# A decoder layer: router logits carried as eight extra columns of x instead of transposed rows multiplied by the gate in every pair

**Profile.** The page is one execution under the profiler, slowest core; times in us unless marked ns, Lnnn a source line. Parts: engine busy times, 40 slices in busy tenths (PEclk is TensorE's granted clock), DMA queues, the critical chain, the costliest instruction groups (busy, mean ns, idle before and its releaser), DMA issues. The chain is left out here.

```text
span 1646.9 us, 40014 instructions
## 1 busy us (share of the span) xinstructions
PE 1541.1 (94%) x12564; PEld 1402.8 (85%) x12565; DVE 1139.6 (69%) x2708; ACT 939.4 (57%) x2280; POOL 823.0 (50%) x760
## 2 busy tenths in 40 slices
PE   4789999999999999799999999999899889999995
PEld 3689999999999999689998989988888768888884
DVE  4877777877777777577777777778877674333453
ACT  3567777777777777344444444444356666654442
POOL 2578888887888887322222222222155663722221
PEclk8799999999999999799999999999999899999998
DMA  6111111111111112120000000000011432422453
GB/s 193 52 63 46 45 45 45 52 60 45 45 45 45 45 45 75 33 84 8 7 6 6 13 6 6 6 6 8 7 40 40 138 105 75 130 67 66 152 169 126
DMA packets 67669, 92.72 MB, mean 56 GB/s; under 512 B 7818, under 2 KB 56334, under 8 KB 67600
## 3 DMA queue, kind: packets, MB, share of 16 engines
q1 hardware_dynamic: 57904, 72.55, 14.6%
q0 software_dynamic: 6816, 16.86, 2.9%
q10 hardware_dynamic: 2880, 2.43, 0.4%
HBM read 59.67 MB, written 33.97 MB: 57 GB/s over the span
## 5 line engine op out<-in xcount | busy, mean ns | idle before, releaser
L1774 POOL TENSOR_TENSOR p<-p,rden 128x512 f32<-128x512 f32 x128 | 131.2, 1046 | 365.4 <-DVE rden L1628 365.3
L1114 POOL TENSOR_TENSOR t<-t 128x384 f32<-128x384 f32 x128 | 154.2, 1214 | 48.3 <-DVE t L921 48.2
L2140 DVE TENSOR_TENSOR hT_lo<-ring,hT_hi 128x512 fp32r<-128x512 f32 x78 | 53.9, 691 | 161.6 <-ACT hT_hi L2052 158.3
L2218 POOL DMA_INDIRECT ys_dram<-y_out,idx_at x78 | 77.8, 997 | 170.7 <-ACT y_out L2064 159.1
L667 PE MATMUL ring<-wa_lo,xT_hi 128*128 128x384 f32 (+2 forms) x320 | 125.6, 393 | 19.4 <-ACT qkT L819 13.9
L699 PEld LDWEIGHTS ring<-v,aT 128*128 128x128 f32 x1024 | 124.7, 194 | 2.1 <-DVE yT_lo L944 1.1
L699 PE MATMUL ring<-v,aT 128*128 128x65 f32 x1024 | 123.3, 274 | 1.2 <-ACT aT L798 0.9
L1517 ACT COPY pT<-ring 128x512 f32<-128x512 f32 x128 | 69.1, 592 | 96.3 <-PE ring L1409 96.2
L1120 POOL TENSOR_TENSOR f_sb<-var_y,pow_half 128x8 f32<-128x8 f32 x64 | 113.2, 1769 | 9.4 <-DVE var_y L951 9.4
L668 PE MATMUL ring<-wa_hi,xT_lo 128*128 128x384 f32 (+2 forms) x320 | 114.8, 359 | 0.0
L669 PE MATMUL ring<-wa_hi,xT_hi 128*128 128x384 f32 (+2 forms) x320 | 114.7, 358 | 0.0
(11 more groups left out here) (249 smaller groups left out, 5359.1 us busy)
## 6 DMA issues: line engine op xcount, KB each, us to landing
gate_all<-gate_dram SPq DMA_DIRECT2D x32, 512.0 KB
in<-xs_dram SPq DMA_DIRECT2D x78, 129.0 KB, 2.1
xs_dram<-zero_row SPq DMA_DIRECT2D x26, 258.0 KB, 4.3
pair<-ys_dram SPq DMA_DIRECT2D x20, 256.0 KB, 3.0
in<-in_ctx SPq DMA_DIRECT2D x16, 256.0 KB, 2.7
w_raw<-in_w SPq DMA_DIRECT2D x8, 512.0 KB, 5.6
x_sb<-in_x SPq DMA_DIRECT2D x1, 3840.0 KB, 19.9
xs_dram<-zero_row SPq DMA_DIRECT2D x26, 129.0 KB, 4.4
```

The source lines that it names most:

```text
L1114: nc.gpsimd.tensor_tensor(t1[j][:], t1[j][:], t2[j][:], ALU.add).then_inc(rope_added, 1)
L1774: nc.gpsimd.tensor_tensor(p_sb[i][:], p_sb[i][:], rden[:, i, :].rearrange("p (h o) -> p h o", o=1).to_broadcast([P, 4, P]), ALU.mult).then ...
```

**Timings so far.**

| What | Before |
|---|---|
| median time of 3 runs (lowest to highest) | 1645.9 us (1643.19 to 1649.18) |
| time of the profiled execution | 1648.62 us |
| its span | 1646.9 us |
| busy share of the span: TensorE matmul, VectorE, ScalarE, GpSimd | 94%, 69%, 57%, 50% |
| self-attention, 100 to 690 us: TensorE, VectorE, GpSimd busy | 574.22, 448.58, 463.03 of 590 us |
| cross-attention, 760 to 1300 us: TensorE, VectorE, GpSimd busy | 528.12, 412.55, 163.40 of 540 us |
| granted clock in both of these stretches | 0.99 |
| passage to the expert stage, 1300 to 1370 us: TensorE, VectorE busy | 54.29, 44.26 of 70 us |
| TensorE waiting for the load of `gate_sb` (once, ending at 687 us) | 4.0 us |
| TensorE waiting for the last logits (once, ending at 1334 us) | 1.6 us |
| ScalarE copy of 512 columns out of the ring (`r_xnT`), mean | 586 ns |
| VectorE making `r_xn`, median of one sequence | 846 ns |

**Task.**

```python
def reference(x, ctx_1024, L0_attn_w_attn, L0_attn_w_proj, L0_attn_ln_w, L0_xattn_w_q, L0_xattn_w_k, L0_xattn_w_v, L0_xattn_w_o, L0_ffn_gate_w, L0_ffn_w1, L0_ffn_w2):
    def _L0_attn_ref(x, w_attn, w_proj, ln_w):
        qkvg = x @ w_attn
        ...
        s = jnp.einsum('bthd,bshd->bhts', q, k) * scale
        logits = DEG * jnp.log(jnp.abs(s) + 1e-30) + log_G[:, :, :, None] - log_G[:, :, None, :]
        ...
        y = (y - mu) / jnp.sqrt(var + 1e-09) * ln_w
        return y.reshape(B, T, hq * d) @ w_proj

    def _L0_xattn_ref(query, key, value, w_q, w_k, w_v, w_o):
        ...
        attn = jax.nn.softmax(scores, axis=-1)
        out = jnp.einsum('bhqk,bhkd->bhqd', attn, v)
        out = out.transpose(0, 2, 1, 3).reshape(B, Q, HEADS * HEAD_DIM)
        return out @ w_o

    def _L0_ffn_ref(x, gate_w, w1, w2):
        router_logits = jnp.einsum('bsd,de->bse', x, gate_w)
        top_logits, top_idx = jax.lax.top_k(router_logits, TOP_K)
        top_w = jax.nn.softmax(top_logits, axis=-1)
        ...
        h = jax.nn.silu(jnp.einsum('bsd,edf->ebsf', x, w1))
        y = jnp.einsum('ebsf,efd->ebsd', h, w2)
        return jnp.einsum('ebsd,bse->bsd', y, combine)
    x = x + _L0_attn_ref(_layernorm(x, axis=-1), L0_attn_w_attn, L0_attn_w_proj, L0_attn_ln_w)
    x = x + _L0_xattn_ref(_layernorm(x, axis=-1), ctx_1024, ctx_1024, L0_xattn_w_q, L0_xattn_w_k, L0_xattn_w_v, L0_xattn_w_o)
    x = x + _L0_ffn_ref(_layernorm(x, axis=-1), L0_ffn_gate_w, L0_ffn_w1, L0_ffn_w2)
    return x
```

**Change tried.** The eight columns of the centred gate (each column of `gate_w` less its mean over the 256 features) join the matrices that make `x`. The input projection of the self-attention gets eight more columns; multiplied by the standard deviation of the row, they give the row of `x` times the centred gate, which is kept behind `x` in `x_sb` (now 264 wide). Both output weights are multiplied once with the centred gate (`RouterColumns`: per weight four jobs of four 128-column transposes, each copied by ScalarE, and two jobs of eight 8-column products, once in turn 1 of the self-attention and once at the start of the cross-attention) and get eight more columns too, so that each addition to `x` adds to these columns as well. The router's logits are then these columns times the reciprocal deviation. The jobs `rT`, `rL`, `lT` and `lL` with their copies go; the counts of the first sort, which shared the bank of `rL`, move into the banks of `wo0` and `wo1` one turn later. The gate comes in with the attention weights and has no load of its own.

```diff
@@ -192,7 +193,7 @@
...
-        self.x_sb = sb("x_sb", [P, B, D])
+        self.x_sb = sb("x_sb", [P, B, DX])
...
@@ -230,19 +231,27 @@
...
-            self.w_first = ctx.enter_context(nc.sbuf_tensor("w_first", [P, E * EW], F32R))
-            self.w_second = ctx.enter_context(nc.sbuf_tensor("w_second", [P, E * EW], F32R))
+            self.w_first = ctx.enter_context(nc.sbuf_tensor("w_first", [P, E * EW + 8 * E], F32R))
+            self.w_second = ctx.enter_context(nc.sbuf_tensor("w_second", [P, E * EW + 8 * E], F32R))
...
-        ctx.enter_context(nc.sbuf_tensor("late_space", [P, 2 * E * EW + XG * W], F32))
+        ctx.enter_context(nc.sbuf_tensor("late_space", [P, 2 * (E * EW + 8 * E) + XG * W], F32))
...
-        cols = slice(2048 * n, 2048 * n + 2048)
-        return self.raw[:, cols], self.w_first[:, cols], self.w_second[:, cols]
+        raw = self.raw[:, 2048 * n:2048 * n + 2048]
+        if n < 3:
+            cols = slice(2048 * n, 2048 * n + 2048)
+            return raw, self.w_first[:, cols], self.w_second[:, cols]
+        hi, lo = (w[:, :, 0:D] for w in self.out_weight())
+        return raw.rearrange("p (k n) -> p k n", n=D), hi, lo
...
+    def out_weight(self):
...
+        return [w[:, 3 * 2048:3 * 2048 + 8 * DX].rearrange("p (k n) -> p k n", n=DX) for w in (self.w_first, self.w_second)]
...
@@ -266,6 +275,47 @@
...
+class RouterColumns:
...
+    JOBS = ("wT0", "wT1", "wG0", "wT2", "wT3", "wG1")
...
+    def __init__(self, nc, sh, name, rows, wT, hi, lo):
+        self.nc, self.sh, self.rows, self.wT = nc, sh, rows, wT.rearrange("p (c k r) -> p c k r", c=KD, k=4)
+        self.hi, self.lo = (w[:, :, D:DX] for w in (hi, lo))
+        self.turned, self.hi_done, self.done = (sh.sem(f"{name}_{n}") for n in ("turned", "rc_hi_done", "rc_done"))
...
+    def read_by(self):
+        return {**{f"wT{n}": (self.turned, 0, n + 1) for n in range(4)}, **{f"wG{i}": (self.done, 0, i + 1) for i in range(2)}}
...
+    def turn(self, pe, bank, n):
...
+        i, c = n // 2, n % 2
+        for k in range(4):
+            last = self.nc.tensor.transpose(bank[:, k * P:(k + 1) * P], self.rows[:, 4 * i + k, c * P:(c + 1) * P], self.sh.ident[:])
+        return last
...
+    def take_turn(self, act, bank, n):
+        self.nc.scalar.copy(self.wT[:, n % 2, :, :].rearrange("p k r -> p (k r)"), bank[:, :]).then_inc(self.turned, 1)
...
+    def multiply(self, pe, bank, i):
...
+        pe.wait_ge(self.turned, 2 * i + 2)
+        for k in range(4):
+            for c in range(KD):
+                last = self.nc.tensor.matmul(bank[:, k * E:(k + 1) * E], self.wT[:, c, k, :], self.sh.gate_sb[:, c, :],
+                                             start=(c == 0), stop=(c == KD - 1))
+        return last
...
+    def take_hi(self, act, bank, i):
+        self.nc.scalar.copy(self.hi[:, 4 * i:4 * i + 4, :], bank[:, 0:4 * E].rearrange("p (k e) -> p k e", e=E)).then_inc(self.hi_done, 1)
...
+    def take_lo(self, dve, bank, i):
+        dve.wait_ge(self.hi_done, i + 1)
+        self.nc.vector.tensor_tensor(self.lo[:, 4 * i:4 * i + 4, :], bank[:, 0:4 * E].rearrange("p (k e) -> p k e", e=E),
+                                     self.hi[:, 4 * i:4 * i + 4, :].bitcast(F32), ALU.subtract).then_inc(self.done, 1)
...
@@ -387,6 +437,14 @@
...
+    def count_one(self, pe, out, i):
...
+        pe.wait_ge(self.hot_done, self.done)
+        return self.nc.tensor.matmul(out, (self.before_b, self.ones_b)[i][:], self.hot_b[:], start=True, stop=True)
...
+    def take_count(self, dve, src, i):
+        self.link(dve, self.nc.vector.tensor_copy(self.counts[:, i, :, :].rearrange("p b e -> p (b e)"), src))
...
@@ -569,7 +631,7 @@
...
-        w_parts = [slice(0, RC + 8), *(slice(RC * j + 8, RC * j + RC + 8) for j in range(1, 4)), slice(VA, VA + KC)]
+        w_parts = [slice(0, RC + 16), *(slice(RC * j + 16, RC * j + RC + 16) for j in range(1, 4)), slice(VA, VA + KC)]
...
@@ -637,6 +704,7 @@
...
+                    sp_.wait_ge(columns.done, 2)
...
@@ -735,6 +803,12 @@
...
+                if it.rep == -1:
+                    bank = it.start(pe, "gm")
+                    pe.wait_ge(w_in[0], 16)
+                    for k in range(KD):
+                        last = nc.tensor.matmul(bank[:, 0:E], minus_mean, stage[:, k, RA:RA + E], start=(k == 0), stop=(k == KD - 1))
+                    last.then_inc(ring_filled, 1)
...
@@ -753,6 +827,12 @@
...
+                if it.rep == 1:
+                    pe.wait_ge(wp_scaled, 1)
+                    for i in range(2):
+                        for n in (2 * i, 2 * i + 1):
+                            columns.turn(pe, it.start(pe, f"wT{n}"), n).then_inc(ring_filled, 1)
+                        columns.multiply(pe, it.start(pe, f"wG{i}"), i).then_inc(ring_filled, 1)
...
@@ -774,9 +854,10 @@
...
+                        pe.wait_ge(columns.done, 2)
...
-                    project(bank[:, 0:D], yT_hi, yT_lo, wp_hi, wp_lo, slice(0, D), 8).then_inc(ring_filled, 1)
+                    project(bank[:, 0:DX], yT_hi, yT_lo, wp_hi, wp_lo, slice(0, DX), 8).then_inc(ring_filled, 1)
...
@@ -845,6 +926,11 @@
...
+                if n == 0:
+                    nc.scalar.copy(wa_hi[:, :, 0:RA], stage[:, :, 0:RA])
+                    act.wait_ge(gate_mid_done, 1)
+                    nc.scalar.copy(wa_hi[:, :, RA:RA + E], sh.gate_sb[:]).then_inc(wa_hi_done, 1)
+                    return
...
@@ -952,14 +1043,14 @@
...
-                nc.vector.tensor_scalar(xn[:], x_sb[:, it.at(1, ahead), :], mean[:, col], rstd[:, col], ALU.subtract,
+                nc.vector.tensor_scalar(xn[:], x_sb[:, it.at(1, ahead), 0:D], mean[:, col], rstd[:, col], ALU.subtract,
...
-                        last = nc.vector.bn_stats(bn6[:, m * unroll + u, :], x_sb[:, m * unroll + u, :])
+                        last = nc.vector.bn_stats(bn6[:, m * unroll + u, :], x_sb[:, m * unroll + u, 0:D])
...
@@ -1035,7 +1133,7 @@
...
-                    nc.vector.tensor_tensor(wp_lo[:], wp_stage, wp_hi[:].bitcast(F32), ALU.subtract).then_inc(wp_done, 1)
+                    nc.vector.tensor_tensor(wp_lo[:, :, 0:D], wp_stage, wp_hi[:, :, 0:D].bitcast(F32), ALU.subtract).then_inc(wp_done, 1)
...
@@ -1045,6 +1143,10 @@
...
+                    if it.m is None and it.rep in (-1, 1):
+                        dve.wait_ge(std_done, 1 if it.rep == -1 else 2)
+                    nc.vector.tensor_scalar(x_sb[:, it.at(1, 1), D:DX], bank[:, RA:RA + E], std[:, bass.ds(it.at(1, 1), 1)], None,
+                                            ALU.mult).then_inc(xg_done, 1)
...
@@ -1055,6 +1157,9 @@
...
+                if it.rep == 1:
+                    for i in range(2):
+                        columns.take_lo(dve, it.filled(dve, f"wG{i}"), i)
...
@@ -1080,8 +1185,9 @@
...
-                    xp = x_sb[:, it.at(1, -2), :]
-                    nc.vector.tensor_tensor(xp, xp, bank[:, 0:D], ALU.add).then_inc(x_added, 1)
+                    xp = x_sb[:, it.at(1, -2), 0:DX]
+                    dve.wait_ge(xg_done, it.at(1, -1))
+                    nc.vector.tensor_tensor(xp, xp, bank[:, 0:DX], ALU.add).then_inc(x_added, 1)
...
@@ -1149,7 +1257,7 @@
...
-            pool.wait_ge(const_step, 12)
+            pool.wait_ge(const_step, 13)
...
@@ -1157,6 +1265,8 @@
...
+                pool.wait_ge(rstd_done, n + 1)
+                nc.gpsimd.tensor_tensor(std[:, cols], var[:, cols], rstd[:, cols], ALU.mult).then_inc(std_done, 1)
...
@@ -1264,11 +1373,11 @@
...
-               "rT", "trA2", "trB2", "k0", "rL", "k1", "AV2", "v00", "v10"]
-        last_turn = ("trA3", "trB3", "AV3", "wo0", "wo1", "rT", "rL")
+               "trA2", "trB2", "k0", "k1", "AV2", "v00", "v10"]
+        last_turn = ("trA3", "trB3", "AV3", "wo0", "wo1")
...
-            "pro": list(next_turn),
+            "pro": [*next_turn, *columns.JOBS],
...
@@ -1281,7 +1390,7 @@
...
-            "wo0": (x_added, 2, -1), "wo1": (x_added, 2, 0), "rT": (r_xnT_done, 1, 0), "rL": (logits_done, 1, 0),
+            "wo0": (x_added, 2, -1), "wo1": (x_added, 2, 0), **columns.read_by(),
...
@@ -1425,12 +1536,14 @@
...
-                three(bank[:, 0:D], [((oT_hi[u][:, k, :], oT_lo[u][:, k, :]), weight(3, k, 0, D))
-                                     for k in range(KO)]).then_inc(ring_filled, 1)
+                if it.kind == "mid" and it.m is None and it.b == 1 or it.kind == "mid" and it.m is not None and it.u == 0:
+                    pe.wait_ge(columns.done, 2)
+                last = three(bank[:, 0:DX], [((oT_hi[u][:, k, :], oT_lo[u][:, k, :]), weight(3, k, 0, DX)) for k in range(KO)])
+                if late(it, SORT_AT + 1):
+                    last = sort.count_one(pe, bank[:, DX:DX + SB * E], 1 - u)
+                last.then_inc(ring_filled, 1)
...
-                if it.kind == "pro":
-                    pe.wait_ge(gate_in, 16)
...
@@ -1468,28 +1581,11 @@
...
-                if it.prev and it.kind != "tail":
-                    bank = start(pe, it, "rT")
-                    pe.wait_ge(r_xn_done, it.b)
```

(150 more changed lines are left out.)

39 lines of the change are left out of this document (19 added, 20 removed).

**Outcome.** New time over old: 1.0019, so close to no change.

The changed kernel takes 1649.29 us (median of 20 runs, 1648.1 to 1656.83) against 1647.47 us for the kernel before (20 runs, 1643.19 to 1650.79). The ratio, formed from runs taken side by side, is 1.0019, with a 95% interval of 1.001 to 1.0028: 0.2% or 3 us slower, within the 0.3% band, and not the 11 us faster that was forecast.

What follows compares the result with a forecast made beforehand. TensorE was taken to bound the kernel where the change acts. About 33 us removed and about 22 us added make 11 us less than 1645.9: 1635 us, 8 times in 10 between 1626 and 1645.

Steps and rivals of the forecast that it cites:

- 7 us for each weight, 14 in all: Multiplying output weights with the gate: about 5 us of TensorE, two exposed ScalarE round trips; 7 us per weight, 14 added.
- Each weight's columns cost 12 us instead of 7, because VectorE and ScalarE come late to them: One-time weight columns: half of the forecast's strongest way to a slower kernel, 12 us per weight where 7 was expected.
- 1.8 us in each of 15 pairs, 27 us: Cross-attention pairs: removed r_xn transposes save 0.88 us, logit products about 0.9 us; 27 us less in all.
- 2 us for the last wait: Last cross-attention pair: the last of the removed waits for VectorE is longer, saving 2 us more.
- The prediction's slower case: Half of the 27 us returns as waits for GpSimd-normalised p, and each weight's columns cost 12 us: 1658 us.
- Eight columns take 3.6 ns: Longer products: eight more columns in 1536 output and 192 input products add 6.3 us at 3.6 ns each.
- The centred gate lengthens the start by about 1.5 us: Kernel start: centring the gate adds about 1.5 us.
- The 4.0 us wait for the gate's load, of which I count 2: Gate load: its 4.0 us wait goes, counted as 2 us saved because the engines meet at a barrier shortly before.
- The expert stage, some 2.5 us: Expert stage: loses its own transposes, products and a wait of 1.6 us, saving some 2.5 us.

**Why the prediction was wrong.**

The forecast was 1635 us, 11 us less than before; the kernel takes 1649.3 us, 1.8 us more than before by the medians and 3 us more by the ratio.

**The main cause.** The change takes 21 us out of the cross-attention and gives back 23.6 us in work that is done once per output weight: transposing it and multiplying it with the gate. With that work left out and the columns filled otherwise, the kernel took 1627.4 us, a ratio of 0.9876 against 1.0019. Of the 23.6 us, some 8.4 are the work itself: with the same jobs set singly or in pairs between wide jobs the kernel took 1634.2 us. The other 15 us come from doing it as one block with waits in it, and most of them are lost to TensorE's clock. The trace of the changed kernel shows two waits of 0.8 us for ScalarE's copies in each block, 3.3 us in all, and a granted clock of 0.57 in the 16 us from 64 us on and in the 12 us from 720 us on. At two levels, 1.00 and 0.50, that is 13.8 and 10.3 us at half speed, so up to 12 us of lost TensorE time. The sum 8.4 + 3.3 + 12 meets the 23.6 us more closely than its parts are known (the 8.4 to some 5 us).

**That it is the clock, and not only the waits.** Sixteen 512-column products, four ahead of each of the four sets of small ones, were added in the waits. The second set of small products in turn 1 of the self-attention then took 1.92 us instead of 3.56, the granted clock in the 16 us there rose from 0.57 to 0.79, and the kernel took 1641.8 us: 0.67%, or 11 us, less than without the extra work, by the ratios. The waits themselves can have given no more than the 3.3 us back, and the added products need TensorE for 3.7 us. The mean clocks of all executions, and not of one trace, say the same:

| Kernel | executions | mean granted clock, median | time at half speed, median (lowest to highest) |
|---|---|---|---|
| before | 7 | 0.972 | 92 us (86 to 102) |
| changed | 20 | 0.9655 | 114 us (102 to 132) |
| column work left out | 4 | 0.973 | 88 us (81 to 104) |
| waits filled | 4 | 0.9735 | 87 us (82 to 95) |
| jobs spread | 4 | 0.974 | 85 us (69 to 92) |

The time at half speed is worked out from the mean clock: twice the span times one less the clock. The changed kernel has 26 to 29 us more of it than its three variants, which is 13 to 14 us of TensorE time. What in the block makes the clock fall stays open: the filling shortened the waits and put wide products between the small ones and the transposes, so the runs don't tell these apart.

**The step that failed: "7 us for each weight, 14 in all".** Measured it is 23.6 us, 11.8 for each weight. The sum held 5 us of TensorE work and two exposed round trips per weight, and both sizes were near (8.4 us for both weights' work, 3.3 us of waits). What it put at nothing is the clock, some 12 us. It was made at the full clock that the steady stretches show, and took the block as something that ends when its last product ends. It did not ask what TensorE does around it: eight-column products and short waits, with the jobs that feed the other engines held behind them. The Trainium skill, in "TensorE: Matmul & The Clock Gate", section "Terms", gives the penalty of a throttled clock as the throttled time times one less the granted share. By that rule the estimate from the clocks of this trace is the same 12 us.

**"Each weight's columns cost 12 us instead of 7, because VectorE and ScalarE come late to them".** This part of the prediction's way to a slower kernel names the measured size, but by luck. The waits for ScalarE were 1.6 and 1.7 us per weight, as the sum had them, and none for VectorE stands in the block; what was added is the clock.

**"1.8 us in each of 15 pairs, 27 us", and 2 us for the last wait.** The mechanism was right and the size a little high. A steady pair went from 38.19 to 36.69 us, 1.50 us less where 1.8 less 0.18 for the longer products was forecast. In all, the 15 pairs after the first gained 21.3 us, not 26. Thirteen of the 15 removed sets stand in the first 14 of these pairs, which gained 19.0 us; the other two and the longer wait stand in the last stretch, which gained 2.3 us where 5.2 were forecast. There TensorE's waits for p grew from 2.5 to 5.3 us; presumably the removed transposes and their wait had covered part of them. The prediction's slower case, in which half of the 27 us returns as waits for p, holds to that extent in one pair of 16; in the steady pairs the trace shows no such wait.

**"Eight columns take 3.6 ns", 6.3 us in all.** This held for the output product of the cross-attention (0.1 us in 24 products). In the self-attention 25 turns cost 1.6 us more, 0.06 us each, where 0.11 was forecast (1.3 to 2.3 us in the traces of the four kernels that have these columns).

**"The centred gate lengthens the start by about 1.5 us".** It did not. With the column work left out, turn 5 began at 143.15 us, against 143.08 before the change. Why the start has room for it was not looked into.

**"The 4.0 us wait for the gate's load, of which I count 2".** About right: the stretch across the barrier became 1.6 us shorter, with another wait of 2.1 us in its place. In the traces of the three variants it became 0.5, 1.2 and 3.5 us shorter, so the size isn't well known.

**"The expert stage, some 2.5 us".** Behind the first transposes of the expert stage the changed kernel gained 0.4 us, and 1.7 us with the column work left out or spread. The wait of 1.6 us for the logits went, and a wait of 2.2 us for VectorE's `hT_lo` came.

Together the terms other than the column work came out 5 us worse than forecast (20 us less without it, where 25 were forecast), and the column work 10 us worse. In the profiled execution of the changed kernel a further stretch at half clock, 117 to 131 us, follows a wait of TensorE for VectorE of 4.4 us. All five kernels have this wait (4.0 us before, 4.4 in the others), and behind it the traces show half speed for 3.4 us before the change, 6.8 with the column work left out, 3.4 with the waits filled and 3.4 with the jobs spread. The 14 us cost this one trace some 5 us more than the 3.4 did, as much as lies between the two spans; how often other executions have it isn't known, and nothing shows that the change brings it.

**What to carry to other kernels.**

Work that is done once still has to be costed where it stands: a chain of small products and copies, put as one block into an engine that is otherwise full, costs its own time, its round trips, and what the clock loses in it and behind it. Here some 8 us of work cost 24 us as a block and 8 us when its jobs were set between wide ones, and that decided between 0.2% slower and 0.7% faster. When a trace shows an engine busier with fewer instructions, compare the duration of one same operation in both traces, and the granted clock of that stretch, before looking for new waits.

**What the runs showed of the hardware.**

- The granted clock fell to 0.5 in a stretch in which TensorE was hardly idle. In the changed kernel it was busy 15.2 of 16 us and 11.2 of 12 us there, with waits of 0.9 us at most and 8-column products between them, and it ran at half speed for 14 and 10 us, well into wide products that follow. In turn 1 it was at 1.00 up to 66 us and at 0.50 behind that. What TensorE did just before was a wait of 0.8 us, sixteen records of 8-column products and a set of transposes.
- More work made the kernel faster: 3.7 us of wide products in the waits saved 11 us by the ratios (interval of the ratio 0.9933 to 0.9971 against 1.001 to 1.0028).
- The same wait is not always followed by the same time at half speed: behind TensorE's wait of 4.0 to 4.4 us for VectorE near 110 us it was 3.4, 14, 6.8, 3.4 and 3.4 us in the five traces. From 56 to 58 us, where three of the kernels run the same TensorE instructions, one trace has a granted clock of 0.50 and two have 1.00. The Trainium skill, "TensorE: Matmul & The Clock Gate", section "What's actually happening", says that the moment at which the clock changes varies from run to run of one kernel. The traces here agree as far as one of each kernel can.
